# Norm pieces, masks and output rows dealt anew over the eight head pairs of a fused attention and MLP kernel

### What does this kernel compute?

```
x = x + 0.5 * (layernorm(x) @ sign(W).T)                 # "ffn1"
# attention block, added to x; input a = layernorm(x)    # "in"
h = layernorm(a) * ln1_g + ln1_b                         # "ln1"
Q, K = elu(h @ Wq) + 1, elu(h @ Wk) + 1;  V = h @ Wv     # 16 heads of 64
S, z = cumsum_t(K outer V), cumsum_t(K)
o = (Q . S) / max(Q . z, 1e-6);   a1 = a + o @ Wo
u = layernorm(a1) * ln2_g + ln2_b                        # "ln2"
x = x + a1 + gelu(u @ Wf1) @ Wf2
x = x + 0.5 * (layernorm(x) @ sign(W).T)                 # "ffn2"
```

### Which lines change?

Work is moved between pairs and within them; no operation is added or dropped. In short: on VectorE the ffn2 norm comes before the mask of pair 4 and not after the pair; the kT piece comes ahead of the mask in pair 5 as in most others; in pairs 6 and 7 the output rows of the pair before come ahead of the mask; in the first two batches masks, norms and low weights are placed anew, and one weight subtraction goes to batch 1. On TensorE the turning of the ffn2 rows moves from the head of pair 6 to the end of pair 5, pair 4's output is turned in `pr_k`, and the first products and the first pairs are reordered. ScalarE follows.

```diff
@@ -257,10 +257,10 @@
             return slice(i * HEAD, (i + 1) * HEAD)
 
         def turned_to(p):
-            return pr_k if p == NP - 3 else ks
+            return pr_k if p in (NP - 4, NP - 3) else ks
 
         def ffn1_slot(turn):
-            return 1 if turn.attn > 0 else 2
+            return 1 if turn.attn > 0 else 3
 
         X0_PARTS = [part for g in range(2) for part in token_parts(x[0], x_in, g * NH, (g + 1) * NH)]
 
@@ -547,13 +547,15 @@
                 def value_pass(i, w, xn, first, last):
                     return pe.matmul(v_banks[i], xn[:, i * P:(i + 1) * P], w[:, 2, 0:T], start=first, stop=last)
 
-                pe.wait_ge(w_lo_set, 1)
                 pe.wait_ge(ones_set, 1)
                 pe.wait_ge(head_x_set, 2)
                 for g in range(2):
                     pe.wait_ge(head_xn_hi_set, g + 1)
                     for i in (2 * g, 2 * g + 1):
                         value_pass(i, w_hi, xn_hi, True, False)
+                    if g == 0:
+                        pe.wait_ge(w_lo_set, 1)
+                    for i in (2 * g, 2 * g + 1):
                         value_pass(i, w_lo, xn_hi, False, False)
                     pe.wait_ge(head_xn_lo_set, g + 1)
                     for i in (2 * g, 2 * g + 1):
@@ -563,11 +565,11 @@
                 pe.wait_ge(w_lo_set, 3)
                 project_q(b, 0)
                 project_v(b, 4)
+                project_v(b, 5)
                 turn_k(b, 0)
-                project_v(b, 5)
+                project_v(b, 6)
                 project_k(b, 1)
-                for i in range(6, NC * NV):
-                    project_v(b, i)
+                project_v(b, 7)
                 keys_values(b, 0)
 
             def between_batches(turn):
@@ -603,8 +605,10 @@
 
             def turn_out(b, p):
 
-                if p == NP - 3:
+                if p == NP - 4:
                     pe.wait_ge(k_rows_set, b * NP + NP)
+                elif p == NP - 3:
+                    pe.wait_ge(oT_set, b * NP + p)
                 elif p == NP - 2:
                     pe.wait_ge(state_set, (b * NP + NP) * (NC - 2))
                 elif p == NP - 1:
@@ -632,7 +636,7 @@
                     v_ready(b, (p // VP + 1) * NC - 1)
                 if b * NP + p > 0:
                     pe.wait_ge(state_set, (b * NP + p) * (NC - 2))
-                if p >= 3 or (b > 0 and p == 0):
+                if 3 <= p < NP - 1 or (b > 0 and p == 0):
                     pe.wait_ge(oT_set, b * NP + max(p - 2, 0))
                 for c in range(NC - 1):
                     for e in range(2):
@@ -717,8 +721,6 @@
                     out_projection(turn, 2 * p - 3)
                 elif p == 5 and turn.back is not None:
                     turn_y(turn)
-                elif p == 6 and turn.late is not None:
-                    turn_rows(turn, "ffn2_T", "ffn2", turn.late)
                 elif p == 7 and turn.late is not None:
                     sign_ffn(turn, "ffn2")
 
@@ -745,34 +747,37 @@
                 for p in range(NP):
                     if p == 0 and turn.late is not None:
                         mlp_down(turn, range(NC - 1))
-                    sign_first = p == ffn1_slot(turn) or p == NP - 2
+                    sign_first = p == ffn1_slot(turn)
+                    scores_first = p == 0 and turn.late is None
                     if sign_first:
                         slot_a(turn, p)
+                    if scores_first:
+                        project_q(b, p + 1)
                     if p + 1 < NP:
                         turn_k(b, p + 1)
                     if not sign_first:
                         slot_a(turn, p)
-                    if p + 1 < NP:
+                    if p + 1 < NP and not scores_first:
                         project_q(b, p + 1)
-                    if p + 2 < NP:
+                    if p + 2 < NP and not scores_first:
                         project_k(b, p + 2)
                     slot_of_passes(turn, p)
-                    late_turn = p == NP - 1 and turn.late is None
-                    if p >= 2 and not late_turn:
+                    if p >= 2:
                         turn_out(b, p - 2)
                     slot_b(turn, p)
-
                     if p > 0:
                         earlier_chunks(b, p - 1)
                         first_keys(b, p - 1, 0, half_filled)
                     scores(b, p)
-                    if late_turn:
-                        turn_out(b, p - 2)
+                    if scores_first:
+                        project_k(b, p + 2)
                     if p > 0:
 
                         pe.wait_ge(half_filled, b * NP + p)
                         first_keys(b, p - 1, 1)
                         all_keys(b, p - 1, av_filled)
+                    if p == 5 and turn.late is not None:
+                        turn_rows(turn, "ffn2_T", "ffn2", turn.late)
                     if p + 1 < NP:
                         keys_values(b, p + 1)
 
@@ -811,9 +816,10 @@
 
             iteration(turns[0])
             pe.wait_ge(back_w_loaded, 16 * 3)
+            pe.wait_ge(wo_lo_set, 1)
+            iteration(turns[1])
             pe.wait_ge(wf1_lo_set, 1)
-            pe.wait_ge(wo_lo_set, 1)
-            for turn in turns[1:]:
+            for turn in turns[2:]:
                 iteration(turn)
 
             def tail_out_projection(p):
@@ -1038,18 +1044,18 @@
                     exp_k(b, 1)
                 first_state(b, 0)
                 for p in range(NP):
-                    if p == 6 and late:
-                        copy_from_mx(turn, "ffn2_T", uT)
                     if p + 1 < NP:
                         copy_k_rows(b, p + 1)
                         exp_q(b, p + 1)
+                    if p == ffn1_slot(turn) - 1 and a is not None:
+                        copy_from_mx(turn, "ffn1_T", uT)
                     if p + 2 < NP:
                         exp_k(b, p + 2)
                     if p >= 2:
                         copy_out(b, p - 2)
-                    if p == ffn1_slot(turn) - 1 and a is not None:
-                        copy_from_mx(turn, "ffn1_T", uT)
-                    elif p == 6 and a is not None:
+                    if p == 5 and late:
+                        copy_from_mx(turn, "ffn2_T", uT)
+                    if p == 6 and a is not None:
                         attention_input(turn)
                     if p == 4 and turn.back is not None:
                         copy_from_mx(turn, "wo", yT)
@@ -1256,24 +1262,26 @@
                     normalise_out(b - 1, NP - 1)
                 if late is not None:
                     mlp_low_half(turn)
+                if b == 0:
+                    copy_v(b, V_ACT)
                 phi(b, 0, "q")
                 if a is not None and b > 0:
                     dve.wait_ge(x_loaded, a * 48)
                     statistics("ffn1", a + 2, x_rows)
-                for i in range(V_ACT, 6):
+                for i in range(V_ACT + (b == 0), 6):
                     copy_v(b, i)
                 if a is not None and b > 0:
                     normalise("ffn1", a + 2, x_rows, rows["ffn1"])
                 copy_v(b, 6)
+                if late is None:
+                    phi(b, 1, "k")
                 copy_v(b, 7)
-                phi(b, 1, "k")
+                if late is not None:
+                    phi(b, 1, "k")
                 states(b, 0)
-                if b == 0:
-                    dve.wait_ge(x_loaded, a * 48)
-                    statistics("ffn1", a + 2, x_rows)
                 for p in range(NP):
 
-                    if p == 0:
+                    if p == 0 and b > 0:
                         normalise("in", b + 2, x1_all[:, b % KEPT, :], y0_all[:, b % KEPT, :])
                     if p == 0 and late is not None:
                         mlp_residual_sum(turn)
@@ -1282,39 +1290,50 @@
                     elif p == 5 and c is not None:
                         attention_residual(turn)
                         ln2_statistics(turn)
+                    elif p == 5 and b == 0:
+                        normalise("ln1", a + 2, x1_all[:, a % KEPT, :], rows["ln1"])
                     elif p == 7 and late is not None:
                         last_ffn(turn)
 
                     if p + 1 < NP:
                         phi(b, p + 1, "q")
-                    if p == 5:
+                    mask_first = p == 0 and late is None
+                    if mask_first:
                         mask(b, p)
                     if p + 2 < NP:
                         phi(b, p + 2, "k")
-                    if p != 5:
+                    if p >= NP - 2:
+                        normalise_out(b, p - 1)
+                    if p == 4 and b == 0:
+                        dve.wait_ge(wo_hi_set, 1)
+                        dve.tensor_tensor(wo_lo[:], wo_raw[:], wo_hi[:].bitcast(F32), ALU.subtract) \
+                            .then_inc(wo_lo_set, 1)
+                    elif p == 4 and b == 1:
```

(24 more changed lines are left out.)

### What does the profiler show before the change?

The page is one execution under the profiler, slowest core; times in us unless marked ns, Lnnn a source line. Parts: engine busy times, 40 slices in busy tenths (PEclk is TensorE's granted clock), DMA queues, the critical chain, the costliest instruction groups (busy, mean ns, idle before and its releaser), DMA issues.

```text
span 537.7 us, 19243 instructions
## 1 busy us (share of the span) xinstructions
PE 502.8 (94%) x8294; PEld 419.4 (78%) x8294; DVE 408.0 (76%) x1105; ACT 327.9 (61%) x655; POOL 158.4 (29%) x177
## 2 busy tenths in 40 slices
PE   5899789989999899999999999998999989999986
PEld 4677667877888778887888778887888868787776
DVE  5689777786688876887778876879778885678654
ACT  4568556667556576566756675566756657556442
POOL 5105230342233440423305322233303242033322
PEclk9899999999999999999999999999999999999999
DMA  7000000000000000000000000000000000000101
GB/s 224 17 15 10 2 2 23 2 2 3 2 22 2 9 15 16 9 2 23 1 21 3 3 22 1 22 2 4 22 1 2 3 18 6 3 3 1 23 1 39
DMA packets 11906, 8.10 MB, mean 15 GB/s; under 512 B 1456, under 2 KB 11312, under 8 KB 11824
## 3 DMA queue, kind: packets, MB, share of 16 engines
q1 hardware_dynamic: 10992, 6.49, 4.5%
q10 hardware_dynamic: 832, 0.39, 0.3%
HBM read 4.79 MB, written 2.10 MB: 13 GB/s over the span
## 4 chain that ended last, share of the span: by engine, by line
PE 65%; DVE 24%; ACT 5%; issue 5%; POOL 1%; DMA 0%; DVEq 0%
DVE probs L1176 7%; PE sc L659 6%; PE pr_k L514 5%; PE pr_q L514 5%; PE avs L677 5%; PE mx L497 4%; PE ks L616 4%; PE sc L514 4%; PE pr_k L623 3%; PE avs L696 3%; PE avs L514 3%; PE mx L466 2%; PE mx L468 2%; PE mx L467 2%; PE ks L640 2%
## 5 line engine op out<-in xcount | busy, mean ns | idle before, releaser
L371 POOL TENSOR_TENSOR oT_lo<-oT,oT_hi 128x512 fp32r<-128x512 f32 x63 | 84.8, 1346 | 163.3 <-ACT oT L1003 163.3
L1176 DVE TENSOR_TENSOR probs<-sc,causal 128x512 f32<-128x512 f32 x128 | 82.3, 685 | 23.5 <-PE sc L659 23.1
L1160 DVE SCALAR_TENSOR_TENSOR kT<-e_k,r_k 128x512 f32<-128x512 f32 x64 | 44.2, 690 | 27.4 <-ACT r_k L971 27.4
L1160 DVE SCALAR_TENSOR_TENSOR qT<-e_q,r_q 128x512 f32<-128x512 f32 x64 | 44.5, 695 | 23.9 <-ACT r_q L978 23.0
L977 ACT ACTIVATE e_q<-pr_q 128x512 f32<-128x512 f32 x64 | 38.4, 599 | 34.6 <-PE pr_q L514 34.6
L659 PE MATMUL sc<-qT,kT 64*64 64x128 f32 (+1 forms) x2048 | 54.9, 245 | 0.0
L989 ACT ACTIVATE k_rows<-pr_k 128x384 f32<-128x384 f32 x64 | 31.5, 492 | 38.4 <-PE pr_k L623 38.4
L659 PEld LDWEIGHTS sc<-qT,kT 64*64 64x64 f32 x2048 | 49.0, 134 | 1.7 <-issue 1.7
L970 ACT ACTIVATE e_k<-pr_k 128x512 f32<-128x512 f32 x64 | 38.7, 604 | 14.7 <-PE pr_k L514 14.6
L1189 DVE TENSOR_TENSOR o_rows<-avs,rden 128x512 f32<-128x512 f32 x64 | 44.3, 692 | 2.2
L623 PE MATMUL pr_k<-turns_and_swap,kT 128*128 128x128 f32 x192 | 33.9, 285 | 12.3 <-DVE kT L1160 12.3
(11 more groups left out here) (240 smaller groups left out, 1225.9 us busy)
## 6 DMA issues: line engine op xcount, KB each, us to landing
x_in<-in_L_attn_x SPq DMA_DIRECT2D x15, 64.0 KB, 2.4
x_in<-in_L_attn_x SPq DMA_DIRECT2D x7, 128.0 KB, 2.1
out<-x SPq DMA_DIRECT2D x7, 128.0 KB, 2.3
out<-x SPq DMA_DIRECT2D x14, 64.0 KB, 2.4
w_raw<-in_L_attn_Wv SPq DMA_DIRECT2D x1, 512.0 KB, 4.3
w_raw<-in_L_attn_Wk SPq DMA_DIRECT2D x1, 512.0 KB, 5.1
w_raw<-in_L_attn_Wq SPq DMA_DIRECT2D x1, 512.0 KB, 5.9
wo_raw<-in_L_attn_Wo SPq DMA_DIRECT2D x1, 512.0 KB, 6.7
```

Source lines behind the costliest of these rows:

```text
L371: pool.tensor_tensor(oT_lo[:, p, :], oT[:, p % 2, :], oT_hi[:, p, :].bitcast(F32), ALU.subtract) \
L1160: dve.scalar_tensor_tensor(to[:, p % 3, :], e[:], 1.0, r[:], ALU.min, ALU.add).then_inc(phi_set, 1)
L1176: dve.tensor_tensor(probs[:, p % 2, e, :, :].rearrange("p (n m) t -> p n m t", n=2), sc[e][:].rearrange("p (n m t) -> p n m t", n=2, t=P), ...
```

### How fast was the old version?

| | us |
|---|---|
| median of three runs | 537.96 (537.84 to 539.24) |
| the profiled execution's own time | 539.49 |
| its span in the profile | 537.7 |
| TensorE matmul (PE) busy | 502.8 (94%) |
| TensorE weight load (PEld) busy | 419.4 (78%) |
| VectorE (DVE) busy | 408.0 (76%) |
| ScalarE (ACT) busy | 327.9 (61%) |
| GpSimd (POOL) busy | 158.4 (29%) |

### What happened to the run time?

The kernel now needs 2.2% less time.

The changed kernel takes 526.64 us (median of four, 526.23 to 526.99) against 538.03 us (four, 537.84 to 539.24): ratio 0.9783, 95% interval 0.977 to 0.9796, 11.4 us less. The spans of the two profiled executions differ by 12.6 us (537.7 and 525.1), more than the medians, because that of before is one of its kernel's longer executions: 537.5 to 537.7 us at a mean granted clock of 0.994 to 0.996, against 536.0 to 536.4 us at 0.998 to 1.000. From the third batch to the tail both traces show 1.00.

The account below looks back on a forecast made before the run. Outside head and tail TensorE was taken to bound the kernel. Gains of 8.7 us in six late-MLP batches, about 1.7 in batch 0, 0.6 in batch 1 and nothing in the head sum to 11.0 us: 527.0 us, range 523.0 to 533.0.

Parts of the forecast that it names:

- the head: Start of the kernel, ahead of the batches: its reordering was counted as nothing.
- the first two batches: Batches 0 and 1: moving one weight subtraction and the norms gives about 1.7 us in batch 0; batch 1 0.6 us.
- VectorE's order in pairs 4 and 5: Six late-MLP batches: kT piece ahead of pair 5's mask, ffn2 norm into 1.03 us idle; the whole 1.07 us gap goes.
- The six batches together: Batches with a late MLP: 1.45 us each, times 6, 8.7 us gained.
- a little: Late-MLP batches: a small unsized gain from the remaining gaps, beside 1.07 + 0.35 + 0.2 = 1.62 us.
- new collisions: Late-MLP batches: some taken off 1.62 us and a little of the rest, leaving 1.45 us per batch.
- The bound of 12.4 us: Six late-MLP batches: TensorE works 57.94 of 60 us, so only about 2.06 us per batch can come back.
- Output rows ahead of the mask in pairs 6 and 7: Late-MLP batches: TensorE's 0.35 us wait for o_rows and its like of 0.2 us go; no new gap due, slack thin.
- The way to 543 us: Pairs 6 and 7, eight batches: later masks hold scores 1 us twice a batch, costing 16 us; slower by over 0.3%: 0.04.

### Why was the prediction right, and which steps were off?

Forecast were 527.0 us, measured 526.64 us, 11.4 us less than before (the two traces differ by 12.6 us). In the two traces ScalarE's first operation on the MLP input, once a batch, marks the batches: a batch with a late part (batches 2 to 7, where the MLP of an earlier batch runs beside the attention) took 63.40 us before and takes 62.04 us after, the last stretch 61.93 and 59.86 us, and the first mark comes at 124.85 instead of 128.57 us. That the total came within 0.4 us is in part luck: the forecast put 0 on the head, which brought 2.23 us, and 2.3 us on the first two batches, which brought 1.49 us in the same traces.

**The main cause is VectorE's order in pairs 4 and 5 of the six batches with a late part.** The forecast was that TensorE waits 1.07 us per batch for the kT piece of pair 7, that VectorE makes it late because a mask stands ahead of it and a 1.11 us norm behind pair 4, and that both can be moved without a new gap. That order undone alone in the changed kernel gives 533.14 us, 6.5 us more, and the wait returns with 1.21 us in each of the six batches. Made alone in the kernel before it saves 6.2 us (531.95 against 538.14 us). That is 6.2 to 6.5 of the 11.4 us. The reason it works is in the timelines: the norm of 1.11 us stands where VectorE had idled 1.03 us for scores, so it costs next to nothing. Counted from the batch's mark, the mask of pair 4 starts at 42.76 us instead of 42.48, and the kT piece at 47.88 instead of 49.83. That piece is ready 1.00 us before TensorE wants it (235.48 and 236.48); the forecast had 1.1 us. As an estimate from this slack, either move undone alone (1.11 us for the norm, 1.2 us for the mask) would bring back only 0.1 to 0.2 us of waiting, and both together 1.3 us, where 1.21 was measured; neither was tried alone.

**The six batches together: right, 8.87 us measured for 8.7 forecast.** The parts, undone one at a time, each against the changed batch of 62.04 us, are 1.07 us (VectorE's order in pairs 4 and 5), 0.33 us (pair 4's output turned in the key bank `pr_k` and not in the state bank `ks`), 0.32 us (output rows ahead of the masks of pairs 6 and 7), and -0.29 us (ScalarE's copy ahead of an exp). They add up to 1.43 us, and a batch became 1.36 us shorter. The forecast had 1.07 us for the first, 0.55 us for the output rows and "a little" for all the rest, less something for new collisions, 1.45 us in all. So the output rows were put too high and the bank, which it did not name, too low, and the sum hid it. Turning the ffn2 rows at the end of pair 5 was not undone alone. The bound of 12.4 us that the forecast began with took the 2.06 us of idling in a 60 us stretch for that of a batch of 63.40 us; by the same rows a batch had 2.18 us.

**Output rows ahead of the mask in pairs 6 and 7: mis-sized.** The forecast took the two waits, 0.35 and 0.20 us, as gained in full, and said no new gap was due behind the later mask of pair 6. With both undone a batch takes 62.36 us, so 0.32 us was gained of 0.55. Two costs are in the traces of the kernel before and the changed one. TensorE goes from the output products of the earlier chunks to the scores of pair 7 in 0.52 us before and in 0.71 us after (starts at 249.41 and 249.93, then at 242.84 and 243.55), for the mask of pair 6 now ends at 243.33 and its first reader starts at 243.38: 0.19 us, with no gap written. The forecast had put the mask's end at 248.2 and its reader at 248.4 us; shifted by the 5.03 us between the marks of the two traces, the measured times are 248.36 and 248.41. So it had seen how thin the slack was and counted no cost for it. And the second MLP product starts 0.73 us after the transposes ahead of it (190.91 to 191.64) instead of 0.36 us (196.34 to 196.70), as the first gelu ahead of it ends only at 191.59: 0.37 us given back. Undone, both distances are back at 0.51 and 0.35 us. These costs sum to 0.56 us and the bracketed waits to 0.55, so by them nothing would be left; from start to start the removed waits brought more, 0.47 us up to the turning of pair 5's output and 0.29 us from the reader of the mask to the turning of pair 6's. The two moves also hang together: with the output rows put back behind the mask in pair 7 alone the kernel takes 529.55 us, about as long as with both put back (529.97), since the wait for pair 6's output rows grows from 0.20 to 0.58 us.

**The head: missed.** The forecast put the head's reordering at nothing. In the traces the first key product comes 2.23 us earlier (16.03 for 18.26 us), the largest single piece outside the six batches. Making the second half of the ln1 rows ahead of a weight's low part cut TensorE's wait for them from 1.49 to 0.38 us. VectorE's order alone does not explain this: before, the low part was done at 12.29 us, and the norm then waited 0.58 us more for GpSimd's inverse root of 128x2, which took 1.81 us beside the low part and takes 0.69 us without it (1.81 us in both traces with the old order of the head, 0.69 us in all six with the new one). And TensorE did not fall to 1.2 GHz behind it: its granted clock is 0.50 from 14 to 16 us before and 1.00 after. The two traces with the old order of the head (the kernel before and VectorE's order alone in it) show 0.50 in that stretch and a first key product at 18.26 and 18.11 us; the six with the new order show 1.00 and 15.79 to 16.08 us. The Trainium skill, "TensorE: Matmul & The Clock Gate", section "What's actually happening", says that the clock has just these two levels and that a gate chooses by how busy the engine has been. The trace agrees in part: 0.50 follows waits of 0.87 and 1.49 us before, and 1.00 stays behind waits of 1.38 and 0.38 us in the changed kernel, so the length of one wait alone does not tell. How much of the 2.23 us is the clock and how much the shorter wait was not tried apart. The traces divide it so: the turning of the second half starts 1.07 us earlier (12.46 for 13.53 us), and from there to the first key product TensorE takes 3.57 instead of 4.73 us, 1.16 us less, with 0.23 us from one value product to the next at 1.00 and 0.42 us at 0.50. The order of the value products was changed with it.

**The first two batches: direction right, size off.** Forecast were 1.7 us for batch 0, from moving the norms and a weight subtraction, and 0.6 us for batch 1. From the first key product to the first mark (the MLP input of batch 2) the traces show 1.49 us (110.31 to 108.82 us). In part it was given back by a new gap: TensorE waits 1.86 us for kT up to 27.57 us, where before it waited 0.88 us (25.90) and 0.72 us (30.04); its clock then reads 0.50 from 30 to 32 us, and the scores of pair 1 take 1.50 us instead of 0.85. In one run, that with pair 4's output turned back into the state bank, the same gap of 1.86 us was followed by no such fall, and the way from the first key product to ScalarE's first operation on the next batch's attention input was 0.75 us shorter (43.55 for 44.30 us). Which of the pieces moved in batches 0 and 1 brings what was not tried.

**The way to 543 us did not come about.** It held that the masks of pairs 6 and 7, each some 1 us later, would hold the next scores for 1 us twice a batch. Counted from the batch's mark, the mask of pair 6 ends 0.7 us later (56.41 for 55.72 us) and holds TensorE for 0.19 us.

The Trainium skill, "Perfetto Trace Analysis", section "Optimization Strategies", says that when the matmul engine is idle for others one should optimize the engines that block it. The trace agrees with a turn to it: nothing on VectorE became shorter (a mask takes 685 ns before and 684 ns after), only its order changed, and TensorE's share went from 94 to 96%.

### What carries over to other kernels?

When one engine is busy for nearly all of a steady stretch (here 57.94 of 60 us), its gaps bound what a reordering can win there: list them, find for each what the releasing engine did just before, and look for an idle spot of that engine, of the same size, a little earlier; a norm of 1.11 us moved into 1.03 us of idling was worth 6.2 to 6.5 us here. Test each moved piece alone, as a bundle that gains 11.4 us can hold one that costs: ScalarE's copy put back gave 525.74 us, 0.9 us below the whole change. And count the head apart: here a wait of 1.49 us, the clock behind it and the order of the value products were worth 2.23 us together, where nothing had been forecast.

### What was not expected of the hardware?

- A small GpSimd operation took 2.6 times as long beside a large one of VectorE: the inverse root of 128x2 in the head took 1.81 us while VectorE subtracted a 128x1024 weight (1.22 us), and 0.69 us when VectorE did not. All eight traces agree with their order. That VectorE slows it is read from this coincidence and was not tried apart.

- A wait of 1.86 us can be followed by TensorE at 1.2 GHz, or not: behind the one that ends at 27.57 us the granted clock is 0.50 from 30 to 32 us in the changed kernel, and 1.00 in the kernel that turns pair 4's output in the state bank, with the same wait. Of the six traces with this wait five show the fall. Repeated executions of that second kernel fit it: 528.57 us at a mean granted clock of 0.998, and 529.28 to 529.51 us at 0.996 to 0.997. The wait in the changed kernel, its window, then the window of the other:

```profile
27.57 0.55 PE L627 MATMUL pr_k<-turns_and_swap,kT 128*128 128x128 f32 x3 [1.86 <-DVE kT L1166]
```

```profile
30.00:32.00 2.00, 2.00 (x63) 2.00 (x65) 1.35 (x2) 1.08 (x2) 0.54 (x1) 0.50 0.00 0
```

```profile
30.00:32.00 2.00, 2.00 (x93) 1.90 (x84) 1.68 (x3) 0.98 (x3) 0.60 (x1) 1.00 0.03 8
```

- A wait can hide from the list of gaps. Between the transposes and the second MLP product of the changed kernel no bracket stands, although the starts lie 0.37 us further apart than before. Before, then after:

```profile
196.34 0.60 PE L616 MATMUL ks<-turns_and_swap,o_rows 128*128 128x128 f32 x4
196.70 0.48 PE L480 MATMUL mx<-u_hi,wf_hi 128*128 128x512 f32 x1
```

```profile
190.91 0.60 PE L620 MATMUL ks<-turns_and_swap,o_rows 128*128 128x128 f32 x4
191.64 0.50 PE L480 MATMUL mx<-u_hi,wf_hi 128*128 128x512 f32 x1
```

Gaps of TensorE fell by some 2 us a batch and the batch by 1.36 us; the starts of like instructions in both traces show where the rest went.
